# Early-fusion block with factored attention: feature transfers issued by ACT one a unit, POOL's join ahead of its multiply, and PE's waits moved to the first reader

## The edit

The six loads of a head's stacked features leave SP's order, but for those of head 0. ACT issues one at the end of each of the units 0 to 5 (odd head) and 18 to 23 (even head), with the semaphore waits for the stored tiles ahead of the first one of each side. On POOL the join stands ahead of the multiply. PE waits for the exponent features where it waited for all, for the stacked features behind the exponential (`exped`), ahead of the first matmul that reads them, and for the values ahead of the first weighing of the new head.

```diff
-                    def load_head(h, m, par):
+                    def load_first_head():
...
-                            if tile == 0:
-                                load_head(2 * j + 1, j, 1)
...
-                            if tile == 6:
-                                load_head(2 * j + 2, j + 1, 0)
...
-                    def head_ready(h, m, par):
+                    def exponent_ready(h):
+
+                        pe.wait_ge(job_done, JPH * (h + 1))
+
+                    def features_ready(m, par):
 
                         pe.wait_ge(w_in[par], 16 * 6 * (m + 1))
-                        pe.wait_ge(job_done, JPH * (h + 1))
+
+                    def values_ready(m, par):
+
                         pe.wait_ge(v_in[par], 16 * (m + 1))
...
                             if w == SECOND - 1:
-                                head_ready(2 * j + 1, j, 1)
+                                exponent_ready(2 * j + 1)
                             if w == STEP - 1:
-                                head_ready(2 * j + 2, j + 1, 0)
+                                exponent_ready(2 * j + 2)
                             pe.wait_ge(first_copied, u + 1)
                             exponent_fill(ahead)
                             chain_fill(j, w, 0)
                             chain_fill(j, w, 1)
+                            if w == 2:
+                                values_ready(j, 0)
+                            if w == SECOND + 2:
+                                values_ready(j, 1)
                             if sums:
                                 weigh(j, w - 2)
                             pe.wait_ge(exped, u + 2)
+                            if w == SECOND - 1:
+                                features_ready(j, 1)
+                            if w == STEP - 1:
+                                features_ready(j + 1, 0)
                             pair_fill(ahead, PAIRS - 1, AHEAD_SLOT).then_inc(last_filled, 1)
...
+                    def load_part(h, m, par, n):
+
+                        side, place = n // 3, n % 3
+                        which = ((0, 1, 0), (0, 0, 1))[side][place]
+                        if place == 0:
+                            for slot in range(SLOTS):
+                                act.wait_ge(feat_stored[slot], 16 * (slot_sum(STORES_OF, slot, TILES) * m +
+                                                                     slot_sum(STORES_OF, slot, (2 * PF * par + PF * (side + 1) - 1) // GROUPS + 1)))
+                        if n == 0 and not (type(m) is int and m == 0):
+                            act.wait_ge(chain_filled, MULS * (STEP * (m - 1) + (STEP if par else FREE)))
+                        feat = S["feat"][bass.ds(h, 1)].rearrange("o s a f p n -> (o s) a f (p n)")
+                        act.dma_start((wq, wk)[side][place * PF:(place + 1) * PF, par].rearrange("f p n -> f (p n)"),
+                                      feat[side, which]).then_inc(w_in[par], 16)
...
                             if not (first and w == 0):
                                 square_again(u - 1, w - 1)
+                            if w < 6:
+                                load_part(2 * j + 1, j, 1, w)
+                            if FREE <= w < FREE + 6:
+                                load_part(2 * j + 2, j + 1, 0, w - FREE)
...
+                            join(STEP * j + w + 1, w + 1)
                             if w % EVERY == 0:
                                 multiply(j + 1, w // EVERY)
-                            join(STEP * j + w + 1, w + 1)
```

More of the change, by code:

```diff
@@ L630, in load_pows @@
                                          rows[two * ODD:two * ODD + 1].broadcast_to([ODD, PAIRS, N])).then_inc(pows_in[side], 16)
-                    def load_head(h, m, par):
+                    def load_first_head():
                         for slot in range(SLOTS):
[L635 to L641, removed]
+                            sp.wait_ge(feat_stored[slot], 16 * slot_sum(STORES_OF, slot, CROSS + 1))
                         for side in range(2):
                             for place, which in enumerate(((0, 1, 0), (0, 0, 1))[side]):
-                                sp.dma_start((wq, wk)[side][place * PF:(place + 1) * PF, par].rearrange("f p n -> f (p n)"),
-                                             feat[side, which]).then_inc(w_in[par], 16)
+                                sp.dma_start((wq, wk)[side][place * PF:(place + 1) * PF, 0].rearrange("f p n -> f (p n)"),
+                                             S["feat"][0, side, which].rearrange("f p n -> f (p n)")).then_inc(w_in[0], 16)
                     def load_v(h, m, par):
@@ L671, in _ @@
                         if tile == CROSS + 2:
-                            load_head(0, 0, 0)
+                            load_first_head()
                     load_pows(1, 0)
@@ L821, in step @@
                             chain_fill(j, w, 5)
-                    head_ready(0, 0, 0)
+                    exponent_ready(0)
                     exponent_fill(0)
                     pe.wait_ge(exped, 1)
+                    features_ready(0, 0)
                     pair_fill(0, PAIRS - 1, AHEAD_SLOT).then_inc(last_filled, 1)
```

## The computation

```python
h = einsum('bsf,fd->bsd', x.reshape(8, 1024, 29), W) + pe      # tokens
h = concatenate([h, txt], axis=1)                              # (8, 1152, 128)
# attention on layernorm(h), 8 heads of 16 dimensions:
diff = q[:, :, :, None, :] - k[:, :, None, :, :]
s = where(abs(diff) < 1e-8, R, sin(R * diff) / diff)
a4 = prod(s, axis=-1) ** 4
out = einsum('bhqk,bhkd->bhqd', a4 / (sum(a4, -1) + 1e-6), v) @ w_proj.T + b_proj
h = h + out
h = h + ffn(layernorm(h))       # layernorm, mixing, 8 experts 128-512-128 by segment, gelu
```

## Where the time went without the edit

| | before |
|---|---|
| median time | 7397.72 us |
| time of the profiled execution | 7401.95 us |
| span | 7400.1 us |
| PE, DVE, ACT, POOL busy | 5546.7, 5855.0, 4367.4, 4672.6 us |
| 3000 to 5000 us: PE, DVE, ACT, POOL busy | 1743.43, 1850.84, 1400.80, 1584.08 us |
| 3000 to 5000 us: granted clock, DMA share | 0.96, 0.54 |
| attention loop | about 1086 to 6740 us |

### Profiler output for the unedited kernel

The page is one execution under the profiler, slowest core; times in us unless marked ns, Lnnn a source line. Parts: engine busy times, 40 slices in busy tenths (PEclk is TensorE's granted clock), DMA queues, the critical chain, the costliest instruction groups (busy, mean ns, idle before and its releaser), DMA issues. The chain is left out here.

```text
span 7400.1 us, 98927 instructions
## 1 busy us (share of the span) xinstructions
PE 5546.7 (75%) x25873; PEld 2334.1 (32%) x25873; DVE 5855.0 (79%) x6424; ACT 4367.4 (59%) x5647; POOL 4672.6 (63%) x2209
## 2 busy tenths in 40 slices
PE   1101018888888888888888888888888888886887
PEld 1101003333333333333333333333333333332555
DVE  4234119999999999989999999999899999996444
ACT  3233117676777677667667676777677667764111
POOL 1122128787777778778777787787788777774000
PEclk6555559999999999999999999999999999997666
DMA  5776845555555555555555555555555555553010
GB/s 144 175 188 162 220 153 158 162 163 163 168 169 163 161 163 163 162 159 170 167 167 163 166 167 163 162 169 164 163 165 164 166 160 166 169 163 122 20 29 23
DMA packets 303806, 1140.45 MB, mean 154 GB/s; under 512 B 36941, under 2 KB 67892, under 8 KB 288756
## 3 DMA queue, kind: packets, MB, share of 16 engines
q1 hardware_dynamic: 303220, 1133.75, 52.0%
HBM read 797.41 MB, written 343.39 MB: 154 GB/s over the span
## 5 line engine op out<-in xcount | busy, mean ns | idle before, releaser
L756 PE MATMUL f_slots<-f_wq,f_wk 108*128 108x384 f16 x13828 | 3130.7, 336 | 517.1 <-DVE f_prod L982 271.8
L982 DVE SCALAR_TENSOR_TENSOR f_expo<-f_slots,f_expo 128x768 f32<-128x768 f32 x2592 | 2459.9, 949 | 386.4 <-PE f_slots L756 190.8
L982 DVE SCALAR_TENSOR_TENSOR f_prod<-f_slots,f_prod 128x768 f32<-128x768 f32 x2592 | 2454.6, 947 | 36.4 <-PE f_slots L756 33.0
L1022 POOL TENSOR_TENSOR f_prod<-f_prod,f_expo 128x768 f32<-128x768 f32 x864 | 1858.1, 2151 | 772.5 <-DVE f_prod L982 764.8
L756 PEld LDWEIGHTS f_slots<-f_wq,f_wk 108*128 108x128 f16 x13828 | 1055.5, 99 | 2763.1 <-DVE f_prod L982 1051.0
L1016 POOL TENSOR_TENSOR f_expo<-f_expo,f_last 128x768 f32<-128x768 f32 x865 | 1593.6, 1842 | 358.0 <-ACT f_last L875 351.6
L747 PE MATMUL f_slots<-f_ex 98*128 98x384 f16 x5190 | 1023.5, 334 | 141.5 <-DMA f_vv<-s_v 79.6
L875 ACT ACTIVATE f_last<-f_slots 128x768 f32<-128x768 f32 x865 | 701.9, 811 | 698.3 <-PE f_slots L756 696.0
L868 ACT ACTIVATE f_prod<-f_slots 128x768 f32<-128x768 f32 x865 | 699.5, 809 | 691.3 <-PE f_slots L756 691.3
L882 ACT ACTIVATE f_pow<-f_prod,f_r 128x768 f32<-128x768 f32 x864 | 802.9, 929 | 96.6 <-POOL f_prod L1022 96.6
L1005 POOL TENSOR_TENSOR f_uu<-f_uu,f_vb 128x1152 f32<-128x1152 f32 x297 | 783.8, 2639 | 72.7 <-DMA f_vb<-s_ktrig 52.3
(11 more groups left out here) (131 smaller groups left out, 3145.3 us busy)
## 6 DMA issues: line engine op xcount, KB each, us to landing
f_wq<-s_feat SPq DMA_DIRECT2D x195, 648.0 KB
f_wk<-s_feat SPq DMA_DIRECT2D x195, 648.0 KB
s_feat<-f_part SPq DMA_DIRECT2D x396, 288.0 KB, 5.3
f_uu<-s_qtrig SPq DMA_DIRECT2D x301, 216.0 KB
f_vb<-s_qtrig SPq DMA_DIRECT2D x301, 216.0 KB
f_uu<-s_ktrig SPq DMA_DIRECT2D x297, 216.0 KB
f_vb<-s_ktrig SPq DMA_DIRECT2D x297, 216.0 KB
f_odd<-s_qpows SPq DMA_DIRECT2D x66, 576.0 KB
```

What stands on the lines that cost most here:

```text
L756: mm = nc.tensor.matmul(slots[:, slot, k, 0:QC], wk[:, par, pair, kt], wq[:, par, pair, q], start=True, stop=True)
L982: nc.vector.scalar_tensor_tensor(limb, slots[:, CHAIN_SLOTS[c % 2], :, 0:QC], GNORM, limb, ALU.mult, ALU.mult).then_inc(chained, 1)
L1022: nc.gpsimd.tensor_tensor(prod[:, w % RING], prod[:, w % RING], expo[:, w % RING], ALU.mult).then_inc(completed, 1)
```

## Forecast, written ahead of the run

DVE was taken to bound the attention loop, busy 1850.84 of 2000 us (0.93). Gains 120 + 40 + 10 less 75 for ACT's issues made 95 us: 7398 - 95 = 7303 us, likeliest 7300, range 7200 to 7420.

## On the chip

Slower: a run takes 2.3% more time than it did.

The change makes the kernel slower: 7573.44 us (median of four runs, 7560.23 to 7576.72) against 7395.92 us, ratio 1.0227, 95% interval [1.0211, 1.0244].

A forecast was written before the change was run, and what follows sets the result against it.

The forecast's parts named there:

- the spread as a gain of 10 us: SP's feature transfers: spread out, they stop 3.9 MB landing in one burst ahead of POOL's operands; 10 us gained.
- 75 us for 384 issues: ACT, between second squaring and next exponential: 12 issues a step at 0.4 us, 154 us, about half reaching DVE.
- its strongest way to slower: ACT: an issue over 1 us holds up each exponential, costing 307 us against 170 us gains; 7535 us; slower 0.17.
- 120 us for putting the join ahead of POOL's multiply: POOL, every third unit: join no longer behind a 2.64 us multiply; 120 counted of 160 us DVE join waits.
- 40 us for PE's later waits: PE's exponent fill no longer waits for features and values: 62 us over the loop, two thirds felt by DVE.
- 160 us were forecast: POOL's join first, 120 us, and PE's later waits for features and values, 40 us, taken together as gains.

## Review

### Why the prediction was wrong

It forecast 7300 us, faster by about 95 us; the kernel became 177.5 us slower (7573.44 against 7395.92).

**The main cause.** The six transfers of the even head, 648 KB each, issued by ACT one a unit in units 18 to 23, make what SP has in its queue at that time late. With these six alone put back in SP's order, in one burst in unit 18, the kernel took 7356.18 us, 217 us less, and was faster than the kernel before (ratio 0.9929). The late transfers show above all at one reader: POOL multiplies the next odd head's powers in unit 24 and stood idle 110.9 us for them in 3000 to 5000 us, 19.8 us before. That is 10.1 us against 1.75 us in each step, (10.1 - 1.75) x 32 = 267 us. If all of it reached DVE it is more than the whole loss, and the rest of the change gave about 90 us back, by this estimate.

**Why they are late.** It is the spread more than the second queue. With ACT issuing the same six at once in unit 18 the kernel took 7431.63 us, 142 of the 217 us less, and POOL's wait for the powers was 45.1 us in 2000, as with all on SP (49.5 us). The 75 us that this burst costs more on ACT than on SP are close to PE's wait for the exponential behind six issues in a row, 24.4 us in 2000, 70 us in the loop. In the first 15 us from the even head's first issue the spread version moved 139 GB/s with the DMA engines 54% busy, the burst on ACT 184 GB/s at 76%, the burst on SP in the kernel before 203 GB/s at 74%. What isn't moved then competes later with the values, the tile operands and the powers: in the 17 us from 3953 us on ACT's queue had 36.5% of the engines and SP's 35.9%. SP's three issues of the powers took 16.4 us there, against 7.3 us in the kernel before, so SP itself stood still. The Trainium skill, "DMA: Bandwidth & Descriptors", section "Issuing engines are not separate DMA queues", says that transfers of different issuers run on the same 16 DMA engines and interleave; the trace agrees: in those 17 us (36.5% and 35.9%) both queues used the same engines, and the mean DMA share of 3000 to 5000 us was 0.54 before and after, at 165 and 160 GB/s.

**The step that failed: the transfers' effect on others.** The prediction counted the spread as a gain of 10 us, since 3.9 MB would no longer land ahead of POOL's tile operands, and put its effect on all other transfers at nothing. It looked only at that reader (`f_vb`, 52.3 us of idle before, 50.6 after) and not at the other reads in the same queue. The bytes were the same; when they moved was not. ACT's transfers alone, with POOL's order and PE's waits as before, took 7694.1 us: a cost of 288 us where the prediction had 75 us for issues less 10 us.

**ACT's issues: this cost was not there.** The prediction had 75 us for 384 issues ahead of ACT's exponential, and its strongest way to slower was an issue of over 1 us on ACT. An issue took 0.31 us in the middle (0.63 at most), and it ran while the squaring ahead of it did: in a unit with an issue (3957.42, 0.31 us) the squaring began at 3957.35 and the exponential at 3958.10, 0.75 us apart, and before, with no issue, 4000.72 and 4001.47, also 0.75 us. With the odd head's six on ACT and the even head's on SP, the kernel was 31 us faster than with all on SP. So slower was among the outcomes that the prediction named, but by another mechanism than the one that made it.

**Join first: the waits it was to remove went, and others came.** The prediction took 120 us for putting the join ahead of POOL's multiply and 40 us for PE's later waits. The waits it looked at did go: DVE's 0.75 us behind a multiply, and PE's wait for values, 22.0 us in 2000. But with all transfers on SP and these two changes alone the kernel took 7386.84 us, only 19 us under the 7406.26 us of the kernel before beside it, where 160 us were forecast. DVE's waits for joins had gone from 51 pieces to 23, two a step, and from 56.7 us to 80.9 us in 2000. Two things made that:

- In units 15 and 24 POOL has a multiply of operands and one of powers. The join used to stand between them; now both run in a row, then the completion, then the next join (2.64, 2.64, 1.81 and 2.93 us), and DVE stood idle 1.80 us for that join although no transfer was late. Twice a step this would be 1.8 x 2 x 32 = 115 us, an estimate of what the new order costs once no transfer is late, and near the (56.7 - 19.8) x 5654 / 2000 = 104 us that the removed waits had cost. The prediction looked at the single multiply only.
- POOL's wait for the powers in unit 24 grew from 1.75 to 4.4 us a step, 83 us in 32 steps. That POOL comes sooner to powers that land no sooner is the likely reason, but it is argued and not shown. Some 20 us of the 56.7 us were of this kind already before (POOL waited 19.8 us for powers, nine times), so the new order could not remove these.

Where ACT's transfers were in place, the same two changes were worth 121 us (7694.1 less 7573.44).

**Not a single transfer's fault.** Issuing the odd head's powers ahead of the tile operands, with ACT's transfers as in the change, took 7579.2 us: POOL then waited 96.1 us in 2000 for the next powers in the queue, read in unit 2. With all on SP the same move took 7376.2 us, 11 us less than without it, which isn't resolved: what DVE no longer waited for joins (61.9 us in place of 80.9 in 2000) it waited for PE (73.0 in place of 45.3). Reading the powers one unit later took 7469.48 us and moved the wait to PE (84.2 us in 3000 to 5000). So it is SP's queue as a whole that is late in the second half of a step.

Left open: what of the 75 us between the two bursts is PE's wait for the exponential, and why the odd head's six are no trouble when spread on ACT (7356.18 us against 7386.84 us with all on SP), and how the two queues' packet sizes (about 14 KB on q10, 254.82 MB in 18432 packets; 3 KB on q1, 878.93 MB in 284788) weigh in their sharing; no run varied them alone.

### What to carry to other kernels

Ask of a transfer that is moved or spread not only when its own reader needs it, but what else is in flight at its new time and which reader of that has the tightest date: spreading bulk bytes out of a quiet stretch puts them beside urgent ones. Before counting short waits as a gain, look for the next fixed date in the same step, such as a load that can't be issued earlier; work that gets there sooner may only wait there longer. And when two pieces of work on one engine change places, look at the units in which a third piece stands behind them: there the gain can turn into a wait. A wait that moves to the next read of the same queue when one transfer is put ahead says that the queue is late, not the transfer.

### What the runs showed of the hardware that was not expected

- The issue of a transfer can take far longer than its usual time: SP's first issue of the odd head's powers took 8.18 us with ACT's transfers spread beside it, 1.41 us at the same place of a step before, and 0.61 us at others, and it held up all that SP does behind it.
- An issue of 0.31 us on ACT cost nothing where a squaring of 0.84 us was running ahead of it; six in a row held PE up by 2.2 us.
- At a mean DMA share of 0.54 a step still lost 10 us to late transfers. The mean hides that the engines were 54% busy in the 15 us from 3931.6 us on and 72% busy (36.5 and 35.9) in the 17 us from 3953 us on.
